# A new order for the prologue and block 0 of an adaLN layer, with two products of ones at TensorE's start

### Which function is being tuned?

```python
mod = (_silu(L0_c) @ L0_wmod).reshape(L0_c.shape[0], 6, 1, -1)
sa, ca, ga, sb, cb, gb = (mod[:, 0], mod[:, 1], mod[:, 2], mod[:, 3], mod[:, 4], mod[:, 5])
ga = (2 * (ga >= 0) - 1) * jnp.maximum(jnp.abs(ga), 0.25)
gb = (2 * (gb >= 0) - 1) * jnp.maximum(jnp.abs(gb), 0.25)
h = _layernorm(x, axis=-1) * (1 + ca) + sa
x = x + ga * attention(h)     # six projections of h mixed with the token before (w, k, a, v, r, g),
                              # a scan over time, a group norm of 16 heads, times g, @ W_out.T + b_out
h = _layernorm(x, axis=-1) * (1 + cb) + sb
x = x + gb * ffn(h)           # relu(h @ W1 + b1) @ W2 + b2, inner width 2048
```

### What was edited?

The loads of the prologue come in quarters and in another order; the modulation rows of the attention are made quarter by quarter, and TensorE makes two products of a tile of ones ahead of them. `gate_columns` makes the gates on 128 partitions from turned columns instead of on two rows. The four later rows follow the projections 0 to 3 of block 0, one each. All weight splits of VectorE and GpSimd are on VectorE. The functions `body` lose their conditions: block 0 has its own `first_body` on TensorE, ScalarE and VectorE, and the loop's body is as before.

```diff
-GATE_STEPS = 6
-def gate_out(dve, gate, raw, bias, rows, step, before):
-    dve.tensor_copy(raw, rows).then_inc(step, 1)
+GATE_STEPS = 5
+def gate_columns(dve, gate, raw, columns, step, before):
+    dve.tensor_copy(raw, columns).then_inc(step, 1)
     ...
-    dve.tensor_tensor(raw, bias, gate, ALU.mult).then_inc(step, 1)
...
+    LATER = ("attention gate", "scale", "shift", "gate")
+    later_source = ("gate", "scale", "shift", "gate")
+    later_columns = [aux(1)[:, n * KC * batches:(n + 1) * KC * batches] for n in range(len(LATER))]
+    gate_views = [row.rearrange("o (b c p) -> p (o c) b", b=batches, p=P) for row in gate_dram]
 # SyncE
+        def load_wmod_part(k):
+            sp.dma_start(wmod_y[:, :, k, :],
+                         wmod_view[:, k, 0:2 * D].rearrange("p (q d) -> p q d", q=2))\
+              .then_inc(wmod_part_in[k], 16)
+        def store_gate(row, slot):
+            part = gate_cols[:, slot].rearrange("p (c b) -> p c b", b=batches)
+            for b in range(batches):
+                sp.dma_start(gate_views[row][:, :, b], part[:, :, b], allow_slow_non_contiguous=True)\
+                  .then_inc(gates_out, 16)
         sp.dma_start(cT[:], cT_in).then_inc(c_in, 16)
-        load_wmod("scale", 1)
-        load_wmod("shift", 0)
-        (ident, mix, gn_wb, keep, b1)
-        load_x(0)
-        load_weight(0)
+        for k in range(2):
+            load_wmod_part(k)
+        for s in range(SUB):
+            sp.dma_start(xt[:, s], x_view[s]).then_inc(x0_in[s] if s < SUB - 1 else x_in, 16)
+        for k in range(2, KC):
+            load_wmod_part(k)
+        (ident, mix)
+        for k in range(KC):
+            sp.dma_start(w_raw[:, 0, k], w_view[0][:, k]).then_inc(w0_in[k], 16)
         load_weight(1)
+        (gn_wb, keep, b1, bias)
         load_wmod("gate", 2)
+        load_x(1)
         load_weight(2)
-        load_weight(3)
-        (bias)
-        load_x(1)
-        load_weight(4)
-        load_weight(5)
         sp.wait_ge(mod_done, 2)
         load_wmod("scale", 4)
         load_wmod("shift", 3)
+        load_weight(3)
+        load_weight(4)
+        sp.wait_ge(later_done, 1)
+        load_wmod("gate", 5)
+        load_weight(5)
         load_weight(NP)
-        sp.wait_ge(gate_rows_done, 1)
-        load_wmod("gate", 5)
         sp.wait_ge(gate_step, GATE_STEPS)
-        sp.dma_start(gate_views[0], gate).then_inc(gates_out, 16)
-        sp.dma_start(gate_views[1], gate_raw).then_inc(gates_out, 16)
-        sp.wait_ge(gate_step, 2 * GATE_STEPS)
-        sp.dma_start(gate_views[2], gate).then_inc(gates_out, 16)
+        store_gate(0, 0)
+        sp.wait_ge(biased, 1)
+        store_gate(1, 1)
         exchange_rows(1)
 # TensorE
+        def modulate_first():
+            for k in range(KC):
+                pe.wait_ge(wmod_part_in[k], 16)
+                for q in (1, 0):
+                    last = pe.matmul(mod_rows[q], silu[:, k, :], wmod_y[:, q, k, :],
+                                     start=k == 0, stop=k == KC - 1)
+                    ...
+        def first_body():
+            for m in range(NP):
+                for k in range(KC):
+                    project(0, m, k)
+                if m == 0:
+                    pe.wait_ge(h_ready, KC)
+                if 1 <= m < NP - 1:
+                    turn_later(m - 1)
+                if m < NP - 2:
+                    later_rows(m)
+        pe.wait_ge(ones_set, 1)
+        for _ in range(2):
+            pe.matmul(ps[:, 7], gates[:, 0, 0:P], gates[:, 0, :], start=True, stop=True)
         pe.wait_ge(silu_ready, 1)
-        modulate(0)
-        pe.wait_ge(const_in, 5 * 16)
-        turn_modulation(0)
-        pe.wait_ge(mod_set, 1)
-        for c in range(KC):
+        modulate_first()
+        pe.wait_ge(ident_in, 16)
+        transpose_x(0)
+        turn_modulation(1)
+        turn_modulation(0)
+        for c in range(1, KC):
             transpose_x(c)
 # ScalarE, prologue
-        for c in range(KC):
-            modulated(0, (c,))
-            if c < 2:
-                scale_prev(0, c)
-        hi_piece(0, 0)
-        scale_prev(0, 2)
-        split_hi(1)
-        pieces(0, 1, 4)
+        for c in range(KC + 1):
+            if c < KC:
+                modulated(0, (c,))
+            if c > 0:
+                hi_piece(0, c - 1)
+            scale_prev(0, c)
+        split_hi(1)
+        scale_prev(0, KC + 1)
 # ScalarE, first_body
+            pieces(i, 4, 5)
+            out_of_psum(i, 0, range(KC))
+            pieces(i, 5, 7)
+            split_hi(2)
+            pieces(i, 7, 8)
+            copy_rows(0)
+            split_hi(3)
+            split_hi(4)
+            pieces(i, 8, 11)
+            ...
+            copy_rows(1)
+            split_hi(5)
+            ...
 # VectorE, prologue
-        take_modulation(0)
-        set_current(0)
-        layer_norm(0)
-        dve.wait_ge(w_in[0], 16)
-        for k in range(KC):
-            dve.tensor_copy(w_hi[:, 0, k], w_raw[:, 0, k]).then_inc(w0_hi_set, 1)
-        mix_piece(0, 0)
-        for n in range(KC):
-            piece(0, n)
+        layer_norm(0)
+        first_shift_out()
+        ...
+        take_modulation()
+        set_current(0)
+        for k in range(KC):
+            dve.wait_ge(w0_in[k], 16)
+            dve.tensor_copy(w_hi[:, 0, k], w_raw[:, 0, k]).then_inc(early_hi_set, 1)
+            weight_lo(dve, early_hi_set, k + 1, w_raw[:, 0, k], w_hi[:, 0, k], w_lo[:, 0, k],
+                      w_ready[0])
+            mix_piece(0, k)
+            lo_piece(0, k)
+        split_lo(1)
+        mix_piece(0, KC)
 # VectorE, first_body: split_lo(2) ahead of pieces 8 to 11, split_lo(3) and the first gate after
 # them, split_lo(4) and split_lo(5) ahead of pieces 16 to 19, split_lo(NP) ahead of piece 20, and
 # behind the last group_variance:
+            take_later(1)
+            take_later(2)
+            feed_forward_gate()
 # GpSimd
+        pool.memset(gates[:, 0, :], 1.0).then_inc(ones_set, 1)
-        for k in range(KC):
-            weight_lo(pool, w0_hi_set, k + 1, w_raw[:, 0, k], w_hi[:, 0, k], w_lo[:, 0, k],
-                      w_ready[0])
-        split_lo(1)
-        (in block 0: split_lo(3), split_lo(5), split_lo(NP))
```

More of the change, by code:

```diff
@@ L254, in attention @@
     y_lo = sb("y_lo", [P, KC, TOK], F32R)
-    wmod_tile = {"scale": wmod_y[:, 0], "shift": wmod_y[:, 1], "gate": g_sig[:]}
+    wmod_tile = {"shift": wmod_y[:, 0], "scale": wmod_y[:, 1], "gate": g_sig[:]}
     o_stage = sb("o_stage", [P, 2, D])
     cT = sb("cT", [P, KC, batches])
+    bias = sb("bias", [P, KC])
+    gate_cols = sb("gate_cols", [P, 4, KC * batches])
     sig = sb("sig", [P, KC, batches])
@@ L519, in bank_free, with turn_modulation, later_rows, turn_later @@
                 wait(pe, act_out, (PIECES - KC) * i + n + 1 - (KC if m > V_AT else 0))
[L521 to L528, removed]
+        def modulate_first():
[4 more added lines that the diff above has]
+                                     start=k == 0, stop=k == KC - 1)
+                    if k == KC - 1:
+                        last.then_inc(mod_done, 1)
+        def turn_modulation(q):
+            pe.wait_ge(mod_rows_set[q], 1)
+            modulation_columns(pe, mod_columns[q], mod_rows_sb[:, q], ident, batches, mod_turned)
+        def later_rows(n):
+            pe.wait_ge(wmod_in[later_source[n]], 32 if n == 3 else 16)
+            modulation_rows(pe, aux(0)[0:batches], wmod_tile[later_source[n]], silu, later_done)
+        def turn_later(n):
+            pe.wait_ge(later_row_set, n + 1)
+            if n == 1:
+                pe.wait_ge(gate_step, 1)
+            modulation_columns(pe, later_columns[n], later_row, ident, batches, later_turned)
         def project(i, m, k, between={}):
@@ L671, in split_hi, with first_scale_out, copy_rows @@
             weight_hi(act, w_in[m], w_raw[:, m], w_hi[:, m], w_hi_set)
[L673 to L678, removed]
+        def first_scale_out():
+            act.wait_ge(mod_done, 1)
+            act.activation(mod_rows_sb[:, 1, :], mod_rows[1], ACT.Copy).then_inc(mod_rows_set[1], 1)
+        def copy_rows(n):
+            act.wait_ge(later_done, n + 1)
+            act.activation(later_row[:], aux(0)[0:batches], ACT.Copy).then_inc(later_row_set, 1)
         def modulated(b, chunks):
@@ L725, in copy_output, with first_body, body @@
             act.activation(o_stage[:, s % 2], aux(s + 1), ACT.Copy).then_inc(out_copied, 1)
-        def body(i, before, after):
-            first, j = not before, i - 1
+        def first_body():
+            i = 0
             pieces(i, 4, 5)
[L730 to L733, removed]
+            out_of_psum(i, 0, range(KC))
[6 more added lines that the diff above has]
+            pieces(i, 8, 11)
+            out_of_psum(i, 1, (0, 1))
+            pieces(i, 11, 12)
+            out_of_psum(i, 1, (2, 3))
+            copy_rows(1)
+            split_hi(5)
+            for n in range(12, 15):
+                layer_norm(i + 1, n - 12)
```

(192 more changed lines are left out.)

218 lines of the change are left out of this document (78 added, 140 removed).

### What does the profiler show before the change?

The page is one execution under the profiler, slowest core; times in us unless marked ns, Lnnn a source line. Parts: engine busy times, 40 slices in busy tenths (PEclk is TensorE's granted clock), DMA queues, the critical chain, the costliest instruction groups (busy, mean ns, idle before and its releaser), DMA issues.

```text
span 2712.3 us, 35267 instructions
## 1 busy us (share of the span) xinstructions
PE 2656.2 (98%) x11600; PEld 2176.6 (80%) x11600; DVE 1819.8 (67%) x2961; ACT 1118.9 (41%) x1828; POOL 716.2 (26%) x514
## 2 busy tenths in 40 slices
PE   7799999999999999999999999999999999999998
PEld 5478888888888888887778888888888888888887
DVE  7699999999999999999654454445445454445541
ACT  5376776677777776676411111111111111111111
POOL 2032222221122222220422222222222232222222
PEclk8899999999999999999999999999999999999999
DMA  6111111111111111124311212022111212022110
GB/s 234 31 24 39 45 35 45 46 46 46 32 38 39 46 34 43 47 61 115 122 40 39 62 46 62 15 62 56 52 45 33 62 46 62 15 62 58 50 31 16
DMA packets 317807, 141.33 MB, mean 52 GB/s; under 512 B 265160, under 2 KB 265288, under 8 KB 317776
## 3 DMA queue, kind: packets, MB, share of 16 engines
q1 hardware_dynamic: 317776, 140.93, 19.6%
HBM read 74.82 MB, written 33.57 MB: 40 GB/s over the span
## 4 chain that ended last, share of the span: by engine, by line
PE 92%; DVE 4%; SPq 1%; issue 1%; ACT 1%; DMA 0%; POOL 0%; ACTq 0%; DVEq 0%
PE ps L63 30%; PE ps L65 30%; PE ps L64 30%; SPq L414 1%; PE ps L155 1%; DVE w_lo L941 0%; SPq L1455 0%; DVE mixed_in L936 0%; DVE w_lo L148 0%; ACT w_hi L142 0%; ACT w_hi L637 0%; DMA wmod_y<-in_wmod 0%; DVE g_sig L1023 0%; DVE turned L986 0%; DVE g_sum L996 0%
## 5 line engine op out<-in xcount | busy, mean ns | idle before, releaser
L1674 POOL TENSOR_TENSOR hid_lo<-hid,hid_hi 128x512 fp32r<-128x512 f32 x256 | 377.9, 1476 | 972.4 <-DVE hid_hi L1621 972.4
L63 PE MATMUL ps<-w_hi 128*128 128x512 f32 x1536 | 603.1, 393 | 31.1 <-DVE w_lo L941 16.1
L1540 ACT ACTIVATE hid<-ps,b 128x512 f32<-128x512 f32 x256 | 176.2, 688 | 1036.7 <-PE ps L65 1036.6
L64 PE MATMUL ps<-w_lo,w_hi 128*128 128x512 f32 x1536 | 601.0, 391 | 0.0
L65 PE MATMUL ps<-w_hi,w_lo 128*128 128x512 f32 x1536 | 600.7, 391 | 0.0
L1621 DVE CAST hid_hi<-hid 128x512 fp32r<-128x512 f32 x256 | 109.3, 427 | 723.9 <-PE ps L65 599.3
L63 PE MATMUL ps<-w_hi,hid_hi 128*128 128x512 f32 x1024 | 399.2, 390 | 2.4 <-POOL hid_lo L1674 2.4
L63 PE MATMUL ps<-h_hi,w_hi 128*128 128x512 f32 x1024 | 398.9, 390 | 2.6 <-DVE h_lo L1151 1.3
L64 PE MATMUL ps<-w_lo,hid_hi 128*128 128x512 f32 x1024 | 399.0, 390 | 0.0
L65 PE MATMUL ps<-w_hi,hid_lo 128*128 128x512 f32 x1024 | 398.8, 389 | 0.0
L65 PE MATMUL ps<-h_hi,w_lo 128*128 128x512 f32 x1024 | 398.4, 389 | 0.0
(11 more groups left out here) (111 smaller groups left out, 3369.2 us busy)
## 6 DMA issues: line engine op xcount, KB each, us to landing
x2t<-in_x SPq DMA_DIRECT2D x32, 1024.0 KB, 5.4
o<-o_stage SPq DMA_DIRECT2D x64, 256.0 KB, 2.0
x2t<-turned SPq DMA_DIRECT2D x240, 64.0 KB, 2.3
xn<-o SPq DMA_DIRECT2D x15, 1024.0 KB, 6.2
xn<-hT SPq DMA_DIRECT2D x240, 64.0 KB, 2.3
out<-x2t SPq DMA_DIRECT2D x15, 1024.0 KB, 8.1
w_raw<-in_W SPq DMA_DIRECT2D x8, 1024.0 KB, 6.8
wmod_y<-in_wmod SPq DMA_DIRECT2D x4, 1024.0 KB, 10.0
```

Of the source, the lines that this page charges most:

```text
L63: pe.matmul(acc, a_hi, b_hi, start=first, stop=False)
L64: pe.matmul(acc, a_hi, b_lo, start=False, stop=False)
L1540: act.activation(hid[:, j % 2], up_bank[j % 2], ACT.Relu, bias=b1[:, j:j + 1])\
L1674: pool.tensor_tensor(hid_lo[:, j % 2], hid[:, j % 2], hid_hi[:, j % 2].bitcast(F32), ALU.subtract).then_inc(hid_lo_set, 1)
```

### What were the times without the change?

| | us |
|---|---|
| median of 3 runs | 2714.03 (2713.08 to 2714.76) |
| profiled execution | 2714.11 |
| span of its profile | 2712.3 |
| PE / DVE / ACT / POOL busy in the span | 2656.2 / 1819.8 / 1118.9 / 716.2 |

### Faster or slower?

Run time went down by 0.89%.

| | before | after |
|---|---|---|
| median | 2714.4 us (4 runs) | 2689.82 us (4 runs, 2688.46 to 2691.01) |
| ratio | | 0.9911, 95% interval 0.9899 to 0.9922 |
| span of the profile | 2712.3 us | 2688.7 us |
| PE busy, first 235 us | 199.33 us | 223.70 us |

The time fell by 24.6 us, 0.9%. It lies in the range of the forecast, 9.8 us above the 2680 us that the forecast named.

The account below looks back on a forecast made before the run. The prediction took TensorE to bound the kernel outside the start. It summed 12 us from the prologue and 22.6 us from block 0 to 34.6 us won, so 2680 us, range 2671 to 2693.

Parts of the forecast that it names:

- 12 from the prologue: Prologue: the first projection would start at 22 us, 12 us earlier than the 33.89 us read from the profile.
- 22.6 from block 0: Block 0: of 29.6 us lost by TensorE, 7 us would remain, so 22.6 us would be won.
- The first projection starts at 33.89 us: Prologue before the change: a row of the chain was taken as the first projection, the base for 12 us won.
- The prologue's mechanism: Prologue: modulation ends near 15 us, then 3 us for columns and first chunk and 4 us for the first piece.
- the cause is the order of the sync queue: Block 0: the exchange of block 1 waits behind the second gate, its transfers going out only from 105.26 us.
- 29.6 us less 7: Between 34 and 235 us: 29.6 us lost, 21.0 idle and the rest a lowered clock; 7 us would stay lost.
- VectorE with all weight splits kept up: Block 0: VectorE takes five more splits of about 2.3 us and four quarters, and just keeps up.
- what is won reaches the end unchanged: After block 0: later blocks run at TensorE's pace, so the whole 34.6 us would reach the end.
- The way to the other side: Block 0: VectorE and ScalarE stall each other, gate stores delay the exchange, all 34 us lost: 2716 us; chance of slower 0.02.

### Why the prediction held in its time and missed in its steps

The main cause of the 24.6 us is the order of work in two in-order streams during block 0. VectorE stood for 17.6 us between 90 and 145 us: 8.5 us for turned modulation rows, 3.2 us for the product of the second gate, 5.9 us for the exchange of block 1, which the sync queue held behind that gate. Taking these three out of the kernel before, with its prologue and its weight splits untouched and the second gate's store moved to the end of the attention, brought 15.5 us (2698.22 against 2713.69 us). Most of the rest is a first projection that starts 7.8 us earlier.

The forecast was 34.6 us, 12 from the prologue and 22.6 from block 0. Measured from the traces it is 7.8 + 19.8 - 4.0 = 23.6 us, the difference of the spans. All three terms came out against the forecast, each by 2.8 to 4.2 us, and the range of 22 us was wide enough for their sum.

- **"The first projection starts at 33.89 us" was the step that failed.** That row of the chain is the second piece. The chain had passed from TensorE to VectorE's low part and back, and the 12 products of the first piece, from 27.71 us on, had slack and are not on it. After the change the first projection starts at 19.94 us (22 was forecast), so the prologue gave 7.8 us and not 12. TensorE's timeline at that place shows it.
- **The prologue's mechanism was right in direction.** From the end of the modulation products to the first projection took 11.6 us before (16.1 to 27.7) and takes 5.7 us now (14.25 to 19.94). With ScalarE's old order of all four chunks first, the start came 3.8 us later and the kernel took 2693.27 us. Some 2.0 us of that later start are modulation products that end later in that profile (16.2 us against 14.2), and about 1.8 are the order's; 3.1 of the 3.8 us still stood in the lead in the later blocks. What each other step of the prologue gives was not tried.
- **The products of ones do nothing measurable.** The kernel without them took 2689.97 us against 2689.82. With them the first modulation products stand 0.43 us apart and not 0.85, but the second half waits for weights until 10.66 us in any case. The forecast had no term for them, rightly.
- **Block 0: "the cause is the order of the sync queue", the exchange behind the second gate. It was a real wait, but a third of the story.** With the exchange alone ahead of that gate, the kernel before took 2709.68 us, 4.2 us less. The 11.9 us gap of TensorE shrank only to 6.0 us, because VectorE was late by the gate as well. The forecast read the gap off TensorE and gave it to the queue; VectorE's own wait for the exchange, 5.9 us, was the size to take. It counted the whole lost time of the stretch, though, 29.6 us less 7, whatever its cause, and so the total came near by luck of that counting: 19.8 us against 22.6. The loss left in block 0 and the start of block 1 is larger than the 7 us allowed: between 20 and 235 us TensorE is idle for 5.05 us, and its products run at a granted clock of 0.50, 1.2 GHz, from about 19 to 26 and from 135 to 139 us, which costs about another 5 us (products 0.43 us apart there and 0.23 us at 1.00).
- **VectorE with all weight splits kept up, as forecast, and it took on less than the forecast thought.** It has 16.4 us of them, and TensorE's waits for its low parts fell from 16.1 to 4.2 us. The whole splits more are four, two before and six now; the forecast counted five. In the kernel before, each of GpSimd's four whole splits stretched one VectorE operation of 0.7 us to between 4.64 and 5.10 us, together some 16.6 us over what the four take alone. The splits that it took over cost it 11.9 us (16.4 against 4.5), less than the stretching had.
- **4.0 us were given back at the end of the attention; the forecast said that what is won reaches the end unchanged.** 1.9 us of it go in the last attention block. The second gate's rows are stored there as 4-byte elements, which takes 10.2 us; the rows added to x wait for them, and VectorE for those. It is the form of the store that costs. The changed kernel and its three variants that keep this store all lose 1.9 to 3.1 us in that block; in both variants that stored the gate in block 0, the lead was the same in block 15 as in block 2, and so it was in the kernel before with exchange and gate moved, where the store stands at the same place but in two whole rows, 4.5 us from its issue to that of the loads behind it. Moving the store to the start of the loop does not help, though: the load of block 2's x then stands behind it, and the kernel took 2700.59 us. Of the other 2.1 us, 1.1 went at the last projection of the attention and 1.0 in the first block of the feed-forward; their causes were not isolated.
- **The way to the other side, several stalls of 8 us in block 0, did not occur.** The scattered stores of the first gate are issued at 55 to 57 us and the exchange starts at 65.7 us, when its rows are turned.

In the changed kernel, the second gate put back ahead of the 21st piece costs 7.0 us, and its store and the exchange put back behind it cost 5.0 more; the early store spares this kernel the loss at the end of the attention, so the 5.0 us are not the exchange's own share. The 12.1 us that then remain over the kernel before are the 7.8 us of the earlier start and some 4 us that these runs do not divide. Candidates are the gate on 128 partitions, the modulation row made one projection earlier, and the splits off GpSimd. The first and the last met in the kernel before with exchange, gate and store moved: a two-row operation of 0.41 us took 4.72 us on VectorE, while GpSimd split a weight matrix for 5.01 us, and both ended within 0.3 us of each other. The splits cost VectorE time; how much of it reached TensorE was not tried, for no kernel has them moved alone. The Trainium skill, "GPSIMD Engine Reference", section Specifications, says that GpSimd shares its SBUF interfaces with VectorE, with contention for instructions in a 2-port mode or with two SBUF inputs. The traces agree for two inputs: the four operations of 4.64 to 5.10 us in the kernel before read two SBUF tiles each. Whether the one-input operation of 4.72 us runs in a 2-port mode, no run here shows.

On the store of the gate: the Trainium skill, "DMA: Bandwidth & Descriptors", section Specifications, puts the least transfer for line rate at 512 bytes and says that smaller ones are read, modified and written. This case's traces agree in direction: a 2 KB store in 4-byte elements took 10.2 us, where the loads behind a 4 KB store in two whole rows at the same place went out 4.5 us after it. No run here shows what happens to the small ones inside.

### What carries over to other kernels?

When a busy engine has a gap, ask the in-order engine that feeds it for its own waits before giving the gap to a queue: here VectorE's 8.5, 3.2 and 5.9 us named the three causes, where TensorE's 11.9 us named one. A small side task in an in-order stream costs its wait, not its work, so put it where its inputs are long ready; and before moving its store, list what stands behind it in the DMA queue, since a store moved early to win 2 us cost 11. The first row of a line in the chain of waits need not be that line's first instruction.

### What did the runs show of the hardware?

- A VectorE operation of 2 x 512 elements took 0.41 us with GpSimd free and 4.72 and 4.71 us in two runs while GpSimd subtracted a 128 x 2048 tile. In the kernel before, each of four such GpSimd operations (4.57 to 5.39 us) stretched one VectorE operation of 128 x 512 to between 4.64 and 5.10 us, and each of the four ended 0.5 us behind GpSimd's. Beside a GpSimd operation of 128 x 512 (1.71 us) one took 1.39 us. In the kernel after, with GpSimd free of splits, the same operations take 0.69 and 0.74 us in the mean.
- The first products of a kernel on TensorE stand 0.85 us apart and later ones of the same shape 0.43 us, although the profile's granted clock for those first 10 us is 1.00. In the changed kernel with ScalarE's old order, the same products stood 0.85 us apart again from 11.65 to 14.21 us, at a granted clock of 0.50 (1.2 GHz), and 0.43 us at 1.00. So the first ones go at the pace of the lower level, and the row at the very start does not tell it.
- With the products of ones and without them, the granted clock is 0.50 from about 19 to 26 us. But the same prologue does not fix that stretch: with the gate's store early it lay from 20.3 to 23.7 us, and with gate and exchange both put back the clock was 1.00 from 5 to 100 us, though TensorE had stood idle for the same 3.04 us ahead of the first projection. By the second piece that kernel was 2.2 us ahead of the changed one. What decides it no run shows.
